# Second image's statistics eight groups later, map parts and local loads on GpSimd's queue, conv attention's first loads on SyncE

### What is the reference?

```python
def _L0_conv_ref(x, Wk, Wq, Wv, rel_h, rel_w):
    import jax, jax.numpy as jnp
    import numpy as np
    KH = KW = 7
    STRIDE = 1
    PAD = 3
    DIL = 1
    NUM_HEADS = 8
    HEAD_DIM = 32
    IN_CH = 256
    def _out_dim(n, pad, k, dil, stride):
        return (n + 2 * pad - dil * (k - 1) - 1) // stride + 1
    def _patches(x, kh, kw, stride, pad, dil):
        B, C, H, W = x.shape
        oh = _out_dim(H, pad, kh, dil, stride)
        ow = _out_dim(W, pad, kw, dil, stride)
        xp = jnp.pad(x, ((0, 0), (0, 0), (pad, pad), (pad, pad)))
        outs = []
        for i in range(kh):
            for j in range(kw):
                outs.append(xp[:, :, i * dil:i * dil + (oh - 1) * stride + 1:stride, j * dil:j * dil + (ow - 1) * stride + 1:stride])
        return (jnp.stack(outs, axis=2), oh, ow)
    def _center(x, kh, kw, stride, pad, dil):
        B, C, H, W = x.shape
        oh = _out_dim(H, pad, kh, dil, stride)
        ow = _out_dim(W, pad, kw, dil, stride)
        xp = jnp.pad(x, ((0, 0), (0, 0), (pad, pad), (pad, pad)))
        ci, cj = (kh // 2 * dil, kw // 2 * dil)
        return xp[:, :, ci:ci + (oh - 1) * stride + 1:stride, cj:cj + (ow - 1) * stride + 1:stride]
    B, Cin, H, W = x.shape
    nH, hd, _ = Wk.shape
    K = KH * KW
    def proj(Wt):
        return jnp.einsum('bchw,ndc->bndhw', x, Wt).reshape(B, nH * hd, H, W)
    k_map, q_map, v_map = (proj(Wk), proj(Wq), proj(Wv))
    kc = _center(k_map, KH, KW, STRIDE, PAD, DIL)
    oh, ow = (kc.shape[-2], kc.shape[-1])
    L = oh * ow
    kc = kc.reshape(B, nH, hd, L)
    qp, _, _ = _patches(q_map, KH, KW, STRIDE, PAD, DIL)
    vp, _, _ = _patches(v_map, KH, KW, STRIDE, PAD, DIL)
    qp = qp.reshape(B, nH, hd, K, L)
    vp = vp.reshape(B, nH, hd, K, L)
    half = hd // 2
    rel = jnp.concatenate([jnp.broadcast_to(rel_h[:, :, None, :], (nH, KH, KW, half)), jnp.broadcast_to(rel_w[:, None, :, :], (nH, KH, KW, half))], axis=-1).reshape(nH, K, hd).transpose(0, 2, 1)
    logits = jnp.einsum('bndl,bndkl->bnkl', kc, qp + rel[None, :, :, :, None])
    attn = jax.nn.softmax(logits, axis=2)
    out = jnp.einsum('bnkl,bndkl->bndl', attn, vp)
    return out.reshape(B, nH * hd, oh, ow)
def _L1_attn_ref(...):
    ...
    def local_mha(x, in_w, in_b, out_w, out_b, nh):
        Bq, Sq, D = x.shape
        hd = D // nh
        q, k, v = qkv_proj(x, in_w, in_b)
        kp = jnp.pad(k, ((0, 0), (HALF, HALF), (0, 0)))
        vp = jnp.pad(v, ((0, 0), (HALF, HALF), (0, 0)))
        k_win = jnp.stack([kp[:, j:j + Sq] for j in range(WINDOW)], axis=2)
        v_win = jnp.stack([vp[:, j:j + Sq] for j in range(WINDOW)], axis=2)
        q = q.reshape(Bq, Sq, nh, hd)
        k_win = k_win.reshape(Bq, Sq, WINDOW, nh, hd)
        v_win = v_win.reshape(Bq, Sq, WINDOW, nh, hd)
        scores = jnp.einsum('bshd,bswhd->bshw', q, k_win) / np.sqrt(hd).astype(np.float32)
        idx = jnp.arange(Sq)[:, None] + jnp.arange(-HALF, HALF + 1)[None, :]
        valid = (idx >= 0) & (idx < Sq)
        scores = jnp.where(valid[None, :, None, :], scores, -jnp.inf)
        attn = jax.nn.softmax(scores, axis=-1)
        o = jnp.einsum('bshw,bswhd->bshd', attn, v_win).reshape(Bq, Sq, D)
        return o @ out_w.T + out_b
    x_global = global_mha(x, g_in_w, g_in_b, g_out_w, g_out_b, H_GLOBAL)
    x_local = local_mha(x, t_in_w, t_in_b, t_out_w, t_out_b, H_LOCAL)
    x_comb = jnp.concatenate([x_global, x_local], axis=-1)
    x_fused = jax.nn.silu(x_comb @ fus_w1.T + fus_b1) @ fus_w2.T + fus_b2
    x = layer_norm(x + x_fused, gn_g, gn_b)
    x_ffn = jax.nn.silu(x @ ffn_w1.T + ffn_b1) @ ffn_w2.T + ffn_b2
    x = layer_norm(x + x_ffn, fn_g, fn_b)
    return x
...
def _gn(v, G=32, eps=1e-5):
    B_, C_, H_, W_ = v.shape
    g = v.reshape(B_, G, C_ // G, H_, W_)
    m = jnp.mean(g, axis=(2, 3, 4), keepdims=True)
    s = jnp.var(g, axis=(2, 3, 4), keepdims=True)
    return ((g - m) / jnp.sqrt(s + eps)).reshape(v.shape)
...
# --- layer 0 (conv_attn_hybrid) ---
x = x + _L0_conv_ref(_gn(x), L0_conv_Wk, L0_conv_Wq, L0_conv_Wv, L0_conv_rel_h, L0_conv_rel_w)
# --- layer 1 (conv_attn_hybrid) ---
t = _to_tokens(x)
t = t + _L1_attn_ref(_ln_t(t), L1_attn_g_in_w, L1_attn_g_in_b, L1_attn_g_out_w, L1_attn_g_out_b, L1_attn_t_in_w, L1_attn_t_in_b, L1_attn_t_out_w, L1_attn_t_out_b, L1_attn_fus_w1, L1_attn_fus_b1, L1_attn_fus_w2, L1_attn_fus_b2, L1_attn_ffn_w1, L1_attn_ffn_b1, L1_attn_ffn_w2, L1_attn_ffn_b2, L1_attn_gn_g, L1_attn_gn_b, L1_attn_fn_g, L1_attn_fn_b)
t = t + _L1_ffn_ref(_ln_t(t), L1_ffn_gate_w, L1_ffn_gate_b, L1_ffn_W1, L1_ffn_b1, L1_ffn_W2, L1_ffn_b2)
x = _from_tokens(t, x)
return x

```

### What was edited?

In the first stage, the statistics chain of the second image (two small matmuls on TensorE, the small operations on VectorE, the root on ScalarE) moves eight groups later; its two normalisations move two groups later. The 24 stores per image of the map parts (c, h, w) are issued by GpSimd instead of SyncE. In conv attention, ScalarE no longer issues the first four sets of values and the onehots of the second strip buffer; SyncE issues them between the loads of strips 0 and 1. The first three chunks' loads of local attention, issued by SyncE before the last two chunks' stores, are issued by GpSimd as soon as the first four chunks are stored; in local attention itself the further loads are GpSimd's too.

```diff
--- before.py
+++ after.py
@@ -341,32 +341,33 @@
                         w = v_tiles(s)
                         sp.dma_start(sc["vmap"][b, 2 * s * VTILE:(2 * s + w) * VTILE, :].rearrange("(t p) n -> p t n", p=VTILE),
                                      vstage[:, s % NVB, 0:w, :]).then_inc(vstored[s % NVB], 16)
-                    aug = lambda g, h, rows: sc["caug"][g * HPG + h, rows, b * PIX:(b + 1) * PIX]
-                    flat = lambda part: part.rearrange("p s t r c -> p (s t r c)")
-                    wait_all_evacuated(sp, b * NG + c_end)
-                    for g in range(NHG):
-                        for h in range(HPG):
-                            sp.dma_start(aug(g, h, slice(0, HD)), flat(cmap[h * HD:(h + 1) * HD, g, :, :, :, :])).then_inc(c_stored, 16)
-                    for g in range(NHG):
-                        wait_all_evacuated(sp, b * NG + c_end + SROWS * (g + 1))
-                        for h in range(HPG):
-                            sp.dma_start(aug(g, h, slice(HD, HD + WROWS)), flat(rowsc[h * WROWS:(h + 1) * WROWS, g, :, :, :, :])).then_inc(r_stored, 16)
-                    for g in range(NHG):
-                        wait_all_evacuated(sp, b * NG + w_start + WW // XG * (g + 1))
-                        for h in range(HPG):
-                            sp.dma_start(aug(g, h, slice(HD + WROWS, AUG)), flat(colsc[h * WCOLS:(h + 1) * WCOLS, g, :, :, :, :])).then_inc(w_stored, 16)
                 for half in nstored:
                     sp.wait_ge(half, 16 * IMGS * NCH // 2)
                 for half in vstored:
                     sp.wait_ge(half, 16 * IMGS * NVG // NVB)
 
             @block.gpsimd
-            def _(g):
+            def _(g_):
                 nc.gpsimd.memset(xpad[:, :, :, :], 0.0).then_inc(cleared, 1)
                 nc.gpsimd.memset(bdwide, 0.0).then_inc(cleared, 1)
-                g.wait_ge(cleared, 2)
+                g_.wait_ge(cleared, 2)
                 for naug in naug0:
                     nc.gpsimd.memset(naug[AUG // 32 * 32:P, :, :, :], 0.0).then_inc(padded, 1)
+                for b in range(IMGS):
+                    aug = lambda g, h, rows: sc["caug"][g * HPG + h, rows, b * PIX:(b + 1) * PIX]
+                    flat = lambda part: part.rearrange("p s t r c -> p (s t r c)")
+                    wait_all_evacuated(g_, b * NG + c_end)
+                    for g in range(NHG):
+                        for h in range(HPG):
+                            g_.dma_start(aug(g, h, slice(0, HD)), flat(cmap[h * HD:(h + 1) * HD, g, :, :, :, :])).then_inc(c_stored, 16)
+                    for g in range(NHG):
+                        wait_all_evacuated(g_, b * NG + c_end + SROWS * (g + 1))
+                        for h in range(HPG):
+                            g_.dma_start(aug(g, h, slice(HD, HD + WROWS)), flat(rowsc[h * WROWS:(h + 1) * WROWS, g, :, :, :, :])).then_inc(r_stored, 16)
+                    for g in range(NHG):
+                        wait_all_evacuated(g_, b * NG + w_start + WW // XG * (g + 1))
+                        for h in range(HPG):
+                            g_.dma_start(aug(g, h, slice(HD + WROWS, AUG)), flat(colsc[h * WCOLS:(h + 1) * WCOLS, g, :, :, :, :])).then_inc(w_stored, 16)
 
             @block.vector
             def _(v):
@@ -457,15 +458,15 @@
                                 last = part_stats(b + 1, 2 * slot + 1)
                                 if slot == CPI - 1:
                                     aggregate(last)
-                            if i == c_start + 1:
+                            if i == c_start + 9:
                                 deviation(b + 1)
-                            if i == c_start + 5:
+                            if i == c_start + 13:
                                 variance(b + 1)
-                            if i == c_start + 7:
+                            if i == c_end + 1:
                                 inverse(b + 1)
-                            if i == c_end + 1:
+                            if i == c_end + 3:
                                 normalise(b + 1, 0)
-                            if i == c_end + 5:
+                            if i == c_end + 7:
                                 normalise(b + 1, 1)
 
             @block.scalar
@@ -481,7 +482,7 @@
                         a.wait_ge(grp, n + 1)
                         wait_staging(a, b, i)
                         evacuate(0, n).then_inc(ev[0], 1)
-                        if b + 1 < IMGS and i == c_start + 6:
+                        if b + 1 < IMGS and i == c_end:
                             root(b + 1)
 
             @block.tensor
@@ -503,9 +504,9 @@
                     for i in range(NG):
                         n = b * NG + i
                         kind, s, m = groups[i]
-                        if b + 1 < IMGS and i == c_start:
+                        if b + 1 < IMGS and i == c_start + 8:
                             group_mean(b + 1)
-                        if b + 1 < IMGS and i == c_start + 4:
+                        if b + 1 < IMGS and i == c_start + 12:
                             group_deviation(b + 1)
                         if n >= NB:
                             wait_evacuated(t, n - NB)
@@ -638,8 +639,13 @@
 
                 sp.dma_start(ident[:, :], io["ident"]).then_inc(ld_w, 16)
                 load_strip(0)
+                load_values(sp, 0)
                 load_res(0)
+                for m in range(1, NV):
+                    load_values(sp, m)
                 load_strip(1)
+                for g in range(NHG):
+                    load_onehots(nc, io, sp, naug[1], g, ld_h[1])
                 load_res(1)
                 for m in range(U * TILES):
                     u, x = divmod(m, TILES)
@@ -735,11 +741,6 @@
 
             @block.scalar
             def _(a):
-                for m in range(NV):
-                    load_values(a, m)
-                for g in range(NHG):
-                    a.wait_ge(padded[1][g], 1)
-                    load_onehots(nc, io, a, naug[1], g, ld_h[1])
 
                 def exps(n, g):
                     ge(a, (t_done, (n - 1) * 3))
@@ -950,16 +951,7 @@
                         out(sc["gv"][at, :].rearrange("(t p) n -> p t n", p=TILE), vst[:, half, 0, :, :])
                         out(sc["lv"][at_pad, :].rearrange("(t p) n -> p t n", p=TILE), vst[:, half, 1, :, :])
 
-                body(0)
-                with sp.Fori(1, NI - 1) as i:
-                    body(i)
-                sp.dma_start(inputs[4][:, :], io["ident"]).then_inc(l_ld_w, 16)
-                sp.wait_ge(zeroed, 64)
-                for half in range(2):
-                    sp.wait_ge(stored[half], 16 * NSTORE * 2)
-                for c in range(LBUF):
-                    load_local(nc, io, sc, sp, inputs, l_ld, c)
-                body(NI - 1)
+                peeled(sp, NI, body)
 
             @block.gpsimd
             def _(g):
@@ -967,6 +959,13 @@
                 for x in range(2):
                     g.wait_ge(l_consts, x + 1)
                     nc.gpsimd.memset(inputs[0][(1 - x) * LHD:(2 - x) * LHD, :, x, :, :], 0.0).then_inc(l_consts, 1)
+                g.wait_ge(l_consts, 3)
+                g.dma_start(inputs[4][:, :], io["ident"]).then_inc(l_ld_w, 16)
+                g.wait_ge(zeroed, 64)
+                for half in range(2):
+                    g.wait_ge(stored[half], 16 * NSTORE * 2)
+                for c in range(LBUF):
+                    load_local(nc, io, sc, g, inputs, l_ld, c)
 
             @block.tensor
             def _(t):
@@ -1188,15 +1187,19 @@
         with nc.Block() as block:
             @block.sync
             def _(sp):
-                for half in range(2):
-                    sp.wait_ge(p_stored[half], 16 * 9 * NI)
                 for c in range(NCHUNK):
                     sp.wait_ge(normed, (c + 1) * TPC)
                     sp.dma_start(chan(sc["lo"])[:, :, c * CHUNK:(c + 1) * CHUNK], o[:, c % 2, :, :]).then_inc(stored[c % 2], 16)
-                    if c + LBUF < NCHUNK:
-                        load_local(nc, io, sc, sp, inputs, ld, c + LBUF)
                 for half in range(2):
                     sp.wait_ge(stored[half], 16 * NI)
+
+            @block.gpsimd
+            def _(g):
+                for half in range(2):
+                    g.wait_ge(p_stored[half], 16 * 9 * NI)
+                for c in range(NCHUNK - LBUF):
+                    g.wait_ge(normed, (c + 1) * TPC)
+                    load_local(nc, io, sc, g, inputs, ld, c + LBUF)
 
             @block.tensor
             def _(t):
```

### What did one profiled run look like?

One profiled execution on the slowest core, in us unless ns is written; L12 is line 12 of the kernel. 1 busy time (PEld: TensorE's weight loads), 2 busy tenths in 40 slices (PEclk: granted clock), 3 DMA queues, 4 the chain that ended last, 5 costly groups with the idle time before them and its releaser, 6 DMA issues. The chain is left out here.

```text
span 4707.9 us, 92392 instructions
## 1 busy us (share of the span) xinstructions
PE 4177.4 (89%) x31712; PEld 2404.4 (51%) x31712; DVE 3100.2 (66%) x5586; ACT 2461.3 (52%) x4172; POOL 492.9 (10%) x398
## 2 busy tenths in 40 slices
PE   6759899897769999999999999999996888865995
PEld 4536666565634444444444444455552444434994
DVE  3237677664977777777777777777772677764333
ACT  1116566454425555555555555555553566654662
POOL 1000000000000000000000000000001466632331
PEclk9979999898979999999999999999997999987996
DMA  3444444266450020200202020110003222215336
GB/s 131 130 114 96 96 105 104 96 209 213 144 127 30 31 59 32 59 31 33 59 32 59 31 59 31 44 47 31 32 31 101 77 89 92 78 46 154 118 91 196
DMA packets 290183, 392.81 MB, mean 83 GB/s; under 512 B 84755, under 2 KB 264783, under 8 KB 280946
## 3 DMA queue, kind: packets, MB, share of 16 engines
q1 hardware_dynamic: 264554, 290.09, 23.1%
q10 hardware_dynamic: 13480, 69.22, 3.6%
q0 software_dynamic: 11776, 28.14, 1.7%
HBM read 193.42 MB, written 193.85 MB: 82 GB/s over the span
## 5 line engine op out<-in xcount | busy, mean ns | idle before, releaser
L1546 ACT ACTIVATE kprob<-kscore 128x896 f32<-128x896 f32 x1400 | 1278.2, 917 | 948.2 <-PE kscore L1500 948.2
L1576 DVE TENSOR_REDUCE kpart<-kmps 128x1 f32<-128x448 f32 x2744 | 1581.1, 621 | 254.6 <-PE kmps L1484 248.3
L1510 PE MATMUL kacc<-kprob,kvs 128*64 128x448 f32 x5600 | 1305.7, 543 | 10.0 <-ACT kprob L1546 10.0
L1484 PE MATMUL kmps<-kks,kqs 96*64 96x448 f16 x5488 | 927.4, 359 | 27.2 <-DMA kvs<-scratch_gv 25.9
L1500 PE MATMUL kscore<-kqs,kks 97*64 97x448 f16 x5600 | 775.4, 354 | 14.8 <-DMA kqs<-kmt 7.8
L1484 PEld LDWEIGHTS kmps<-kks,kqs 96*64 96x64 f16 x5488 | 323.3, 109 | 499.9 <-DVE kpart L1576 213.4
L1500 PEld LDWEIGHTS kscore<-kqs,kks 97*64 97x64 f16 x5600 | 328.9, 110 | 452.0 <-issue 321.0
L1510 PEld LDWEIGHTS kacc<-kprob,kvs 128*64 128x64 f32 x5600 | 384.9, 137 | 236.0 <-ACT kprob L1546 103.3
L674 PE MATMUL hscore<-hnaug,hcaug 128*112 128x280 f32 x896 | 250.7, 424 | 64.3 <-DMA hcaug<-scratch_caug 23.6
L1594 DVE COPY kaccs<-kacc 128x448 f32<-128x448 f32 x56 | 35.0, 625 | 304.9 <-PE kacc L1510 304.9
L619 ACT COPY hprobT<-htps 100x448 f32<-100x448 f32 x224 | 117.7, 533 | 206.6 <-PE htps L689 205.4
(11 more groups left out here) (267 smaller groups left out, 5137.3 us busy)
## 6 DMA issues: line engine op xcount, KB each, us to landing
scratch_xrows<-kfill ACTq DMA_DIRECT2D x56, 1040.0 KB, 3.9
ext<-scratch_xrows SPq DMA_DIRECT2D x56, 260.0 KB, 3.0
hcaug<-scratch_caug SPq DMA_DIRECT2D x28, 462.0 KB
cy<-scratch_yrows SPq DMA_DIRECT2D x28, 448.0 KB, 11.8
hnaug<-scratch_nmap SPq DMA_DIRECT2D x28, 434.0 KB
hvwin<-scratch_vmap SPq DMA_DIRECT2D x104, 100.0 KB
kqs<-scratch_gq SPq DMA_DIRECT2D x48, 196.0 KB, 5.9
kks<-scratch_gk SPq DMA_DIRECT2D x24, 392.0 KB, 7.5
```

What stands on the lines that cost most here:

```text
L1484: last = nc.tensor.matmul(mps[h * QT:(h + 1) * QT, m % NMB, 0:CHUNK], qs[target][0:SPLIT, chunk, h, j * QT:(j + 1) * QT], ks[target][0:SPL ...
L1510: ins = nc.tensor.matmul(acc[at:at + 2 * HD, 0:CHUNK], vs[s][:, kt, h, :, :].rearrange("p a d -> p (a d)"), prob[:, kt % NPB, h, :], start ...
L1546: nc.scalar.activation(prob[:, kt % NPB, :, :], score[:, kt % 2, :, 0:CHUNK], ACT.Exp, scale=float(HD) ** -0.5).then_inc(expd, 1)
L1576: nc.vector.tensor_reduce(part[:, j, kc:kc + 1], mps[:, m % NMB, 0:CHUNK], AX.X, ALU.max).then_inc(reduced, 1)
```

### What were the times without the change?

| | |
|---|---|
| time, median of 3 runs | 4712.17 us (4705.97 to 4713.87) |
| the profiled execution | 4709.84 us, span 4707.9 us |
| granted TensorE clock, mean | 0.945 |
| busy share of the span | PE 89%, PEld 51%, DVE 66%, ACT 52%, POOL 10% |
| map projections, first stage | 0 to about 290 us |
| conv attention | about 290 to 878 us |
| token projections | about 879 to 1164 us |
| local attention | about 1164 to 1361 us |
| TensorE's idle time between its last token projection and its first local score | 23.2 us |
| SyncE's issue of 8 onehot loads at 153.76 us | 7.91 us |
| SyncE's issue of 24 map part stores of the first image, from 116.18 us | 10.96, 9.27 and 14.89 us, 8 transfers each |
| GpSimd's issue of a direct DMA (scratch_grden<-krden, x16) | 519 ns mean |

### What was expected?

Stages run one after another, so each TensorE gap in the four places touched was counted in full: 6 + 16 + 22 + 16 = 60 us, less 5 us, giving 4712 - 55 = 4657 us, range 4635 to 4690.

### Faster or slower?

The edit saved 0.93% of the run time.

| | before | changed |
|---|---|---|
| time, median | 4709.86 us (4705.97 to 4713.87, 4 runs) | 4665.48 us (4662.51 to 4671.23, 4 runs) |
| ratio | | 0.9907, 95% interval 0.989 to 0.9924 |
| span of the profiled execution | 4707.9 us | 4669.2 us |

The account below looks back on a forecast made before the run.

Parts of the forecast that it names:

- Statistics eight groups later: First stage, before the second image's mean matmul: at most half of TensorE's 13.31 us wait comes back, 6 us.
- Stores behind SyncE's queue at the second image's query maps: First stage, query maps' staging: of TensorE's 18.65 us wait, 16 us return with part stores on GpSimd and onehots issued earlier.
- Exponentials held back by ScalarE's issuing: Start of conv attention: ScalarE issues twenty loads after the first maximum is ready; all 22 us return.
- Last chunks' stores held up by SyncE's local loads at the end of the token stage: End of token projections: TensorE stands 23.2 us; with loads on GpSimd, stores follow the last evacuation, 16 us gained.
- The allowance of 5 us for what is given back: 5 us taken off for GpSimd's slower issue at two stage ends and local loads meeting a busy token stage.
- No new wait was counted at the second strip: Conv attention, strip 1: the same bytes go in order of need, with no new wait counted there.
- Slow issue on GpSimd, 4 us for each map part store, the way named to the other side: First stage: 24 stores take 96 us per image, delaying staging and barrier some 60 us; 4725 us; slower by over 0.2%: 0.06.

### Why the prediction held, and which of its steps did not

The prediction was 4657 us, 55 us less, in a range of 4635 to 4690. Measured: 4665.48 us, 44 us less. The main cause of the gain is that ScalarE no longer issues twenty loads before its first exponential: with that part alone the kernel took 4690.77 us instead of 4711.89, a ratio of 0.9946 (0.9929 to 0.9962). The second is the map part stores on GpSimd's queue: alone 4692.76 us, 0.9954 (0.9937 to 0.9971). The intervals overlap, so the times don't say which is the larger; by the traces the first brings global attention forward by 18.5 us and the second by 13.0. Moving the local loads is worth nothing: alone 4711.32 us, 1.0003 (0.9992 to 1.0014). The three add up to 21 + 19 + 1 = 41 of the 44 us.

- **Statistics eight groups later, predicted 6 us: about right.** The h groups start at 116.4 us before and 111.4 us in the changed kernel. The same instruction started at 111.5 to 116.8 us in four traces with the old place and at 107.3 to 111.4 us in four with the new one, means 114.1 and 108.7. So it is about 5 us, with as much spread between executions; the part was not run alone. The reason given was in part misread. The aggregate did stand behind a value evacuation that had waited for a store, but that was the one at 88.67 us, with 4.54 us of waiting; the wait that ended at 94.70 us lies behind the mean matmul at 91.06 us.
- **Stores behind SyncE's queue at the second image's query maps, predicted 16 us: 20.5 us.** The mechanism held: with only the map part stores moved to GpSimd's queue, TensorE's wait of 18.65 us vanished, and the step from the h groups of the first image to the values of the second shrank by the same 20.5 us.
- **Exponentials held back by ScalarE's issuing, predicted 22 us: 32 us, mis-sized.** I took the scores' own start as given. With ScalarE's loads moved alone, the first scores came 10.1 us into the stage, where they had come 18.3 us into it. Loading in order of need was worth 8 us more, on top of 23. How it did that is not shown: in that run ScalarE's values no longer share the DMA engines with the one load that the first scores need, and the second strip's loads are issued some 10 us later as well.
- **Last chunks' stores held up by SyncE's local loads at the end of the token stage, predicted 16 us: 16.6 us.** Right, and 16.7 us with the local loads moved alone.
- **The allowance of 5 us for what is given back: this is the step that failed.** It is 32 us. No new wait was counted at the second strip (strip 1), and that was false: TensorE waits 9.63 us there for the onehots, the last of the loads that the change put in SyncE's queue at the start of conv attention, and the stage gives back 10.3 us. With the onehots on GpSimd's queue the wait vanished and the stage's exponentials took 13.9 us less. The token stage gives back 14.9 us, of which 13.1 are the local loads': they fill the DMA engines (share 0.99, where it was 0.67 just before), TensorE waits 11.6 us for the next token chunk's load, and the four matmuls behind the wait take 1.5 us longer at a lower granted clock. Moved alone, they cost 16.4 us there and earned 16.7 at the end. In the changed kernel with these loads placed eight chunks later they no longer slowed the token matmuls (257.8 us, as before), but 10.5 us came back as a longer wait before the first local score. And 6.5 us went to GpSimd's drain at the end of the first stage, its wait there until its own transfers have landed; with the last eight column stores issued by SyncE instead they came back.
- **Slow issue on GpSimd, 4 us for each map part store, the way named to the other side: it did not come.** Eight stores of 392 KB were issued in 3.88 us for the second image, where hardly anything else was in flight, and in 8.44 us for the first, not at 4 us each.

The total fell in the range because gains came out 14 us larger than counted and losses 27 us larger. That these two errors offset each other is luck: the sum was nearer than its terms.

The onehots' slowness has a rule in the Trainium skill, DMA: Bandwidth & Descriptors, section "Why a DMA increments its semaphore by 16 and not by 1": a copy is split over the largest number of engines, at most 16, that divides the size of the slowest dimension on both of its sides; for GpSimd's queue alone the section names an exception, in which some direct copies use all 16. By that rule 34 rows from SyncE's queue go to two engines. The trace agrees: one to two tenths of sixteen engines busy, at 40 to 60 GB/s, and from GpSimd's queue a median of 6.8 us to landing.

### What carries over to other kernels?

An engine whose first instruction is late with no wait shown ("issue") may be issuing loads; give them to a queue whose engine has nothing to compute, and order all loads by need over all queues: here the first scores came 8 us earlier by it. Moving transfers off a queue that held up stores is only a gain if the stretch that they move into has room: read the DMA share there first (0.67 was not enough for 4.8 MB more). Before moving a stage's last transfers to GpSimd, look at its drain at the stage's end.

### What was not expected of the hardware?

- GpSimd's drain at the end of a stage lasts until its own transfers have landed: 8.6 us behind the last issue in a quiet stage, 19.7 us with full DMA engines, and 41 ns in a stage where GpSimd had no work. SyncE's drain took 7 ns in the kernel before with stores still in flight.
- Loads of 34 rows run at 40 to 60 GB/s from SyncE's queue, with one or two tenths of the engines busy; from GpSimd's queue, eight of them had a median of 6.8 us to landing.
- GpSimd issues a store of 392 KB in about 0.5 us (3.88 us for eight), no longer than its 12 KB transfers (518 ns).
